# Gated cross-attention block with a routed expert layer: rows sorted by expert through DRAM, two of eight experts computed

## The diff under test

The pipeline has four stages and covers attention and routing alone. For each pair the router's ranks are turned into places: TensorE counts with three matmuls how many rows went to each expert before, and VectorE works out two target rows for each row. Four indirect DMAs, issued by GpSimd, scatter each row twice (once for each chosen expert, with its weight and its home index behind it, 260 words) into a list in DRAM that is sorted by expert. After the last pair a table of 136 tiles is made (128 rows each, 8 of them for the parts that fill up), and the blank ends are stored. Then two more loops run, one after the other. The first goes over the 136 tiles: load 128 rows, transpose, split, one expert's bias matmul and six matmuls with 256 columns, silu, scale by the weight, scatter back home with an indirect DMA. The second goes over the 32 pairs: load the two results of each row, add them on GpSimd, combine, add the residual (kept in SBUF for all pairs), store. Several buffers share memory between the loops.

```diff
...
+    ROW = C + 4
+    REGION = NSEQ * T + P
+    NT = 2 * NSEQ + NE
+    UNROLL = 8
+    SLOTS = 8
...
+        sorted_rows = nc.dram_tensor("sorted_rows", [NE * REGION + NE * P, ROW], F32).ap()
+        routed_rows = nc.dram_tensor("routed_rows", [2 * NSEQ * T, C], F32).ap()
...
-            pairs = [i - k for k in range(5)]
+            pairs = [i - k for k in range(4)]
...
+            sp.wait_ge(scattered, 64 * NPAIR)
+            sp.wait_ge(table_ready, 1)
+            sp.wait_ge(blank_ready, 2)
+            ends = load_ints(end_row[0:1, :], (NE - 1) * REGION + NSEQ * T)
+            for e in range(NE):
+                for k in range(1 if e < NE - 1 else NE + 1):
+                    sp.dma_start(sorted_rows[bass.ds(ends[e] + k * P, P), :], blank[:]).then_inc(blank_stored, 16)
+            sp.wait_ge(blank_stored, 16 * (2 * NE))
...
+            def tiles(i):
+                rows = load_ints(tile_row[0:1, bass.ds(i * UNROLL, UNROLL)], NE * REGION + (NE - 1) * P)
+                for j in range(UNROLL):
+                    wait_alone(sp, st_done, 8 * i + j - 7)
+                    wait_alone(sp, returned[j], 16 * i)
+                    sp.dma_start(xs[:, j, :], sorted_rows[bass.ds(rows[j], P), :]).then_inc(xs_loaded[j], 16)
...
+            def load_parts(p, b, n):
+                wait_alone(sp, mix_ready, p - 1)
+                for k in range(2):
+                    sp.dma_start(parts[:, b, k], routed_pairs[k, p]).then_inc(parts_loaded[b], 16)
+
+            def pairs(i):
+                for b in range(2):
+                    load_parts(2 * i + b, b, i)
+                    if not (isinstance(i, int) and i == 0):
+                        p = 2 * i + b - 2
+                        wait_alone(sp, y_ready, p + 1)
+                        sp.dma_start(out_pairs[p], y[b]).then_inc(y_stored[b], 16)
...
-            def expert_unit(p, e):
-                f, s = divmod(e, 2)
...
-                wait(pe, silu_ready, 8 * p + e - 1)
-                mm(bank[:, :], bias_sel[:], ebias[:, f * 512:(f + 1) * 512], start=True, stop=False)
-                terms = [(l[:, kc, s, :], r[:, kc, 2 * f:2 * f + 2, :])
-                         for kc in range(KC) for l, r in ((x2T_hi, ew_hi), (x2T_hi, ew_lo), (x2T_lo, ew_hi))]
-                for n, (l, r) in enumerate(terms):
-                    last = mm(bank[:, :], l, r, start=False, stop=n == len(terms) - 1)
-                last.then_inc(e_done, 1)
...
+            def count_members(p):
+
+                pe.wait_ge(member_ready, p + 1)
+                wait(pe, value_step, 2 * p)
+                if isinstance(p, int) and p == 0:
+                    pe.wait_ge(setup_step, 3)
+                both = member[:].rearrange("p s e -> p (s e)")
+                first = member[:, 0, :].unsqueeze(1).broadcast_to([P, 2, NE])
+                mm(CB[:, 0:2 * NE], before[:], both, start=True, stop=False, skip_group_check=True)
+                mm(CB[:, NE:3 * NE].rearrange("p (s e) -> p s e", s=2), every[:], first, start=False, stop=False,
+                   skip_group_check=True)
+                mm(CB[:, 2 * NE:3 * NE], every[:], member[:, 1, :], start=False, stop=True,
+                   skip_group_check=True).then_inc(before_done, 1)
...
+            def transpose_rows(i, j):
+
+                pe.wait_ge(xs_loaded[j], 16 * (i + 1))
+                wait(pe, sTl_ready, 8 * i + j - 3)
+                for kc in range(KC):
+                    last = nc.tensor.transpose(TS[j % 4][:, kc * P:(kc + 1) * P], xs[:, j, kc * P:(kc + 1) * P], ident)
+                last.then_inc(st_done, 1)
+
...
+            def expert_tile(t, j, offset):
+
+                at = bass.ds(offset, C)
+                pe.wait_ge(sTl_ready, t + 1)
+                wait(pe, silu_ready, t - 3)
+                bank = ES[j % 4][:, 0:C]
+                mm(bank, bias_sel[:], ebias[:, at], start=True, stop=False)
+                terms = [(l[:, j % 4, kc, :], r[:, kc, at])
+                         for kc in range(KC) for l, r in ((sT_hi, ew_hi), (sT_hi, ew_lo), (sT_lo, ew_hi))]
+                for n, (l, r) in enumerate(terms):
+                    last = mm(bank, l, r, start=False, stop=n == len(terms) - 1)
+                last.then_inc(e_done, 1)
+
...
+            def tiles(i):
+                offsets = load_ints(tile_expert[0:1, bass.ds(i * UNROLL, UNROLL)])
+                for j in range(UNROLL):
+                    transpose_rows(i, j)
+                    if not (isinstance(i, int) and i == 0 and j < 2):
+                        expert_tile(8 * i + j - 2, (j - 2) % UNROLL, offsets[j])
+
+            run_tiles(pe, tiles)
...
-            def silu(p, e):
-                act.wait_ge(e_done, 8 * p + e + 1)
-                wait(act, acc_step, 16 * p + 4 * (e // 2 - 1))
-                nc.scalar.activation(act_e[:, e % 4, :, :], E[e % 2][:, :].rearrange("p (f c) -> p f c", f=2),
-                                     ACT.Silu).then_inc(silu_ready, 1)
+            def rows_hi(i, j):
+                t = 8 * i + j
+                act.wait_ge(st_done, t + 1)
+                wait(act, e_done, t - 3)
+                nc.scalar.activation(sT_hi[:, j % 4, :, :], TS[j % 4][:, 0:C].rearrange("p (k t) -> p k t", k=KC),
+                                     ACT.Copy).then_inc(sTh_ready, 1)
+
+            def silu(t, j):
+                act.wait_ge(e_done, t + 1)
+                wait(act, scaled_ready, t - 3)
+                nc.scalar.activation(act_e[:, j % 4, :], ES[j % 4][:, 0:C], ACT.Silu).then_inc(silu_ready, 1)
...
-            def fetch_silu(p):
-                nc.scalar.activation(table[:, 1:2], table[:, 0:1], ACT.Silu)
-
-            def fetch_exp(p):
-                nc.scalar.activation(table[:, 1:2], table[:, 0:1], ACT.Exp)
...
-            def accumulate(p, f):
-
-                dve.wait_ge(silu_ready, 8 * p + 2 * f + 2)
-                if f == 0:
-                    wait(dve, mt_done, p)
-                for j in range(2):
-                    for s in range(2):
-                        n = 16 * p + 4 * f + 2 * j + s
-                        w = w_tok[:, s, 2 * f + j:2 * f + j + 1]
-                        term = act_e[:, (2 * f + s) % 4, j, :]
-                        if f == 0 and j == 0:
-                            ins = v.tensor_scalar(mix[:, s, :], term, w, None, ALU.mult)
-                        else:
-                            dve.wait_ge(acc_step, n - 1)
-                            ins = v.scalar_tensor_tensor(out=mix[:, s, :], in0=term, scalar=w,
-                                                         in1=mix[:, s, :], op0=ALU.mult, op1=ALU.add)
-                        ins.then_inc(acc_step, 1)
...
+            def copy_row(p):
+                dve.wait_ge(xn2_ready, p + 1)
+                v.tensor_copy(x_row[:, 1, :, 0:C], xn2).then_inc(xn2_copied, 1)
...
+            def router_slots(p):
+
+                dve.wait_ge(before_done, p + 1)
+                v.tensor_tensor(values[:, 0], CB[:, 0:2 * NE].rearrange("p (s e) -> p s e", s=2),
+                                base[:].unsqueeze(1).broadcast_to([P, 2, NE]), ALU.add).then_inc(value_step, 1)
+                dve.wait_ge(value_step, 2 * p + 1)
+                v.tensor_tensor(base[:], CB[:, 2 * NE:3 * NE], base[:], ALU.add).then_inc(value_step, 1)
+                dve.wait_ge(chosen_ready, p + 1)
+                n = 2 * NE
+                v.tensor_tensor(picked[:].rearrange("p v k s e -> p v k (s e)"),
+                                values[:].rearrange("p v s e -> p v (s e)").unsqueeze(2).broadcast_to([P, 2, 2, n]),
+                                chosen[:].rearrange("p k s e -> p k (s e)").unsqueeze(1).broadcast_to([P, 2, 2, n]),
+                                ALU.mult).then_inc(picked_ready, 1)
+                dve.wait_ge(picked_ready, p + 1)
+                v.tensor_reduce(pick[:].rearrange("p v k s -> p (v k s)"),
+                                picked[:].rearrange("p v k s e -> p (v k s) e"), AX_X, ALU.add).then_inc(pick_ready, 1)
+                dve.wait_ge(pick_ready, p + 1)
+                dve.wait_ge(xn2_copied, p + 1)
+                v.tensor_copy(slot[:].rearrange("p (k s) -> p k s", k=2), pick[:, 0])
+                v.tensor_copy(x_row[:, :, :, C], pick[:, 1]).then_inc(row_ready, 1)
...
+            def rows_lo(i, j):
+                t = 8 * i + j
+                dve.wait_ge(sTh_ready, t + 1)
+                v.tensor_tensor(sT_lo[:, j % 4, :, :], TS[j % 4][:, 0:C].rearrange("p (k t) -> p k t", k=KC),
+                                sT_hi[:, j % 4, :, :].bitcast(F32), ALU.subtract).then_inc(sTl_ready, 1)
+
+            def scale(t, i, j):
+                dve.wait_ge(silu_ready, t + 1)
+                slot_reused(dve, returned, i, j, 4)
+                v.tensor_scalar(scaled[:, j % 4, :], act_e[:, j % 4, :], xs[:, j, C:C + 1], None, ALU.mult
+                                ).then_inc(scaled_ready, 1)
...
-            def keep_x1(p):
-                pool.wait_ge(xn2_ready, p + 1)
```

(195 more changed lines are left out.)

421 lines of the change are left out of this document (210 added, 211 removed).

## The computation

```python
x = x + tanh(g_xattn) * xattn(layernorm(x), ctx, ctx)       # 16 heads of 16, causal
t = layernorm(x)                                            # [64, 128, 256]
probs = softmax(einsum('bsh,eh->bse', t, gate_w))           # 8 experts
top2_w, top2_idx = top_k(probs, 2)
expert_out = silu(einsum('nh,edh->ned', t, expert_w) + expert_b)
mixed = sum(take(expert_out, top2_idx) * top2_w)            # two of the eight
x = x + tanh(g_ffn) * einsum('bsh,dh->bsd', mixed, combine_w)
```

## Baseline

| what | value |
|---|---|
| time, median of 3 runs (lowest to highest) | 1314.42 us (1314.04 to 1316.35) |
| span of the profiled execution | 1320.4 us (no other time of that execution is given) |
| mean granted TensorE clock | 0.945 of full speed |
| PE busy | 1240.8 us, 94% |
| VectorE (DVE) busy | 1037.2 us, 79% |
| ScalarE (ACT) busy | 922.8 us, 70% |
| GpSimd (POOL) busy | 588.0 us, 45% |
| DMA | 37.78 MB, mean 29 GB/s |

### Profiler output for the unedited kernel

The page is one execution under the profiler, slowest core; times in us unless marked ns, Lnnn a source line. Parts: engine busy times, 40 slices in busy tenths (PEclk is TensorE's granted clock), DMA queues, the critical chain, the costliest instruction groups (busy, mean ns, idle before and its releaser), DMA issues.

```text
span 1320.4 us, 31753 instructions
## 1 busy us (share of the span) xinstructions
PE 1240.8 (94%) x9176; PEld 1057.5 (80%) x9270; DVE 1037.2 (79%) x3994; ACT 922.8 (70%) x2192; POOL 588.0 (45%) x968
## 2 busy tenths in 40 slices
PE   4899999999999999999999999999999999999986
PEld 3788888888888888888888887888888888888874
DVE  3668778878888878888878888778887888788773
ACT  3677667777777777777678777677776677767653
POOL 4544345544444545445444444454543454444410
PEclk9789899989999989999999999899998999899897
DMA  5100100100000000100110000000010001010000
GB/s 152 38 25 17 33 16 32 32 16 32 32 16 32 32 32 16 32 32 16 32 32 29 18 32 26 22 32 32 16 32 19 28 32 32 16 32 17 9 9 16
DMA packets 39789, 37.78 MB, mean 29 GB/s; under 512 B 3257, under 2 KB 39761, under 8 KB 39761
## 3 DMA queue, kind: packets, MB, share of 16 engines
q1 hardware_dynamic: 39760, 37.43, 9.0%
HBM read 29.02 MB, written 8.39 MB: 28 GB/s over the span
## 4 chain that ended last, share of the span: by engine, by line
PE 82%; issue 8%; DVE 6%; ACT 1%; DVEq 1%; POOL 1%; DMA 0%; SPq 0%; POOLq 0%; ACTq 0%
PE bank L439 22%; PE bank L393 15%; PE bank L379 11%; PE bank L401 10%; PE bank L370 9%; PE bank L361 6%; PE bank L421 2%; PE bank L435 2%; PE bank L503 2%; DVE mix L918 2%; PE bank L422 2%; DVE oT_lo L818 2%; DVE o_sum L897 1%; PE bank L510 1%; DMA w_nat<-in_L_ffn_combine_w_dram 0%
## 5 line engine op out<-in xcount | busy, mean ns | idle before, releaser
L642 ACT ACTIVATE e_q<-neg_s,neg_max 128x128 f32<-128x128 f32 x1024 | 322.3, 393 | 29.3 <-DVE neg_max L873 29.3
L918 DVE SCALAR_TENSOR_TENSOR mix<-act_e,w_tok,mix 128x256 f32<-128x256 f32 x448 | 266.2, 651 | 6.0 <-ACT act_e L659 6.0
L873 DVE CUSTOM_DVE_ANT_0 neg_s<-bank,cst 128x128 f32<-128x128 f32 x1024 | 232.6, 283 | 25.5 <-ACT e_q L642 18.6
L439 PE MATMUL bank<-ew_hi,x2T_hi 128*128 128x512 f32 x512 | 251.3, 491 | 0.0
L880 DVE TENSOR_TENSOR e_lo<-bank,e_hi 128x512 f16<-128x512 f32 x256 | 175.9, 687 | 86.1 <-ACT e_hi L649 84.8
L649 ACT ACTIVATE e_hi<-bank 128x512 f16<-128x512 f32 x256 | 152.6, 596 | 107.6 <-PE bank L401 107.5
L659 ACT ACTIVATE act_e<-bank 128x512 f32<-128x512 f32 x256 | 152.1, 595 | 80.0 <-PE bank L439 79.1
L439 PE MATMUL bank<-ew_hi,x2T_lo 128*128 128x512 f32 x512 | 203.2, 397 | 0.0
L439 PE MATMUL bank<-ew_lo,x2T_hi 128*128 128x512 f32 x512 | 202.2, 395 | 0.0
L393 PE MATMUL bank<-k_hi,q_hi 32*128 32x256 f32 x512 | 170.8, 349 | 2.3 <-POOL q_lo L1133 1.5
L1077 POOL TENSOR_SCALAR k_round<-k 128x512 fp32r<-128x512 f32 x32 | 19.9, 623 | 334.5 <-ACT k L705 334.5
(11 more groups left out here) (139 smaller groups left out, 2835.4 us busy)
## 6 DMA issues: line engine op xcount, KB each, us to landing
x_in<-in_x_dram SPq DMA_DIRECT2D x32, 256.0 KB, 2.7
c_in<-in_ctx_dram SPq DMA_DIRECT2D x32, 256.0 KB, 2.9
x_res<-in_x_dram SPq DMA_DIRECT2D x32, 256.0 KB, 2.9
out_dram<-y SPq DMA_DIRECT2D x32, 256.0 KB, 2.1
w_nat<-in_L_ffn_expert_w_dram SPq DMA_DIRECT2D x8, 256.0 KB, 5.1
w_nat<-in_L_xattn_wq_dram SPq DMA_DIRECT2D x1, 256.0 KB, 5.1
w_nat<-in_L_xattn_wk_dram SPq DMA_DIRECT2D x1, 256.0 KB, 5.4
w_nat<-in_L_xattn_wv_dram SPq DMA_DIRECT2D x1, 256.0 KB, 5.6
```

The costliest lines, as they stand in the source:

```text
L439: last = mm(bank[:, :], l, r, start=False, stop=n == len(terms) - 1)
L642: last = nc.scalar.activation(e_q[:, u % 4, j, :], neg_s[:, u % 2, j, :], ACT.Exp, bias=neg_max[:, u, j:j + 1], scale=-1.0)
L873: last = v.tensor_tensor_reduce(neg_s[:, u % 2, j, :], S[u % 2][:, j * P:(j + 1) * P], causal, -1.0, 3.4e38, ALU.add, ALU.min, accum_out=n ...
L918: ins = v.scalar_tensor_tensor(out=mix[:, s, :], in0=term, scalar=w, in1=mix[:, s, :], op0=ALU.mult, op1=ALU.add)
```

## Forecast, written ahead of the run

The prediction took the attention step to be bound by four engines with 20 to 23 us each in fixed orders, 28.5 us a step. Attention 990 + table 20 + tiles 245 + last loop 109 = 1364, about 1370 us, range 1225 to 1490.

## On the chip

Slower: a run takes 80.8% more time than it did.

The changed kernel takes 2381.97 us (median of 4 runs, 2378.80 to 2386.18) against 1315.38 us before (4 runs, 1314.04 to 1321.14). The ratio is 1.808, with a 95% interval from 1.800 to 1.816.

What follows compares the result with a forecast made beforehand.

Steps and rivals of the forecast that it cites:

- the attention phase: Attention and routing before the tile loop: 45 us of start, 32 steps and 35 us of fill, 990 us.
- The change takes 13.7 us of experts out of TensorE's step.: Attention step: the experts' 13.7 us of TensorE a pair leave it, and TensorE keeps about 21 us.
- VectorE 23, ScalarE 20, GpSimd 23 us a pair.: Attention step: work left on these engines, from 31.7, 28.2 and 18.2 us before; no engine has slack.
- TensorE's 21 us: Attention step: TensorE's work a pair once experts and combination are out, about 21 us.
- I estimate 28.5 us a step.: Attention step: length with four engines at 20 to 23 us each, in fixed orders; 28.5 us.
- the router's chain: Attention step: the router's long chain of small hops inside one step; no separate size given.
- the missing filler: Attention step: no expert work is left to fill the waits; no separate size given.
- Table and blank rows: Between attention phase and tile loop: making the tile table and storing blank rows, 20 us.
- a tile: Tile loop: TensorE 1.1 us, but indirect DMA, DMA round trips and register loading make it about 1.8 us; 245 for 136.
- a pair of the last loop: Last loop: 3.4 us by GpSimd's addition, the loads and the chain through the combination; 109 us for 32.
- GpSimd's indirect DMA: Attention step and tile loop: each put at an addition's 1.3 us, or more in the tile loop; no row prices it.

## Afterwards

### Why the prediction was wrong

The direction was right, the size was not: 1370 us with a range up to 1490 were forecast, and 2382 came out. Of the 1012 us between them 931 lie in the attention phase (990 forecast, 1921 measured).

**The main cause.** The change also reorders the pieces of the attention step on TensorE, ScalarE and VectorE (the excerpt of the diff does not show it): score units and transposes alternate, and a pair's last scores move to the end of the step. A step then takes 59.1 us, where the kernel before took 39.2 us with all experts in it. With the old order of the step put back on these three engines, the count of a pair moved into the next step, and everything else of the change kept, the kernel takes 1713.5 us: the new order, with the count inside it, costs 668 of the 1067 us. The other 399 us are work that no longer overlaps. In that run attention, routing and table take 1273 us up to the first load of a tile, only about 41 us less than the whole kernel before, and the tile loop and the last loop add 439 us behind it.

**"The change takes 13.7 us of experts out of TensorE's step."** The busy time was read rightly, but the inference from it, that TensorE's time is the step's time, was wrong. The kernel before without its expert matmuls took 1318.18 us beside 1318.25 us with them: the granted clock fell from 0.97 to 0.75. Expert matmuls had stood in TensorE's waits and had kept its clock up. In the changed kernel with the old order, 64 useless matmuls a step in their place cost 0.5%, at a clock of 1.00 instead of 0.73. So taking this work off TensorE gained nothing, though the engine was 94% busy and made up 82% of the chain that ended last:

```profile
PE 82%; issue 8%; DVE 6%; ACT 1%; DVEq 1%; POOL 1%; DMA 0%; SPq 0%; POOLq 0%; ACTq 0%
```

With the experts gone from every engine and the routing added, the old order still takes 37.5 us a step, 1.7 less than before.

**"VectorE 23, ScalarE 20, GpSimd 23 us a pair."** These terms held: 25.0, 21.4 and 21.9 us measured. TensorE's 21 us became 36.6 at a clock of 0.61; the prediction left the clock out. With the old order put back it was 28.7 us a step at a clock of 0.73.

**"I estimate 28.5 us a step."** This is the step that failed: 59.1 us were measured. It added some 5 us of waiting to the busiest engine's 23 instead of following the order of the waits. The prediction named the router's chain and the missing filler, and priced them too low. The new order puts the pair's last scores at the step's end; GpSimd's split of the next pair's keys and queries may start only then, and in GpSimd's fixed order the router's counting stands behind it. TensorE waits 10.9 us a step there (349.1 us). With the count moved into the next step and nothing else the kernel took 2270.6 us; the wait moved to the split queries (188.7 us), only 111 us were won, and VectorE still waited 647.1 us for scores. The waits point to how far the scores run ahead for the larger part: VectorE waits 603.6 us for scores in the changed kernel and 5.5 us with the old order. How the 668 us divide between the score order and the other moves of that order was not tried by parts.

**The low clock.** It is not the main cause: the old order takes 37.5 us a step at a clock of 0.73, and a full clock won nothing there. Filling the one long wait with matmuls left the time at 2387.4 us; the clock fell again in what was left of the wait, so that run does not price the clock. With the count moved and seven waits filled the clock was 0.90 and the kernel took 2156.2 us, 114 us less than with the count moved alone. What the filler itself cost in that run is not known, so the low clock may be worth more than that in the new order. The Trainium skill, "TensorE: Matmul & The Clock Gate" (Part 1), says that the throttled state is the default and that activity releases it. The traces agree: a clock of 0.97 at 96% busy, 0.61 at 62%.

**The loops behind the attention.** Table and blank rows were forecast at 20 us and took 20; a tile at 1.8 us and took 2.0 (270 us for 136); a pair of the last loop at 3.4 us and took 5.2 (167 us). Together 457 us against 374: right in kind, 83 us short. GpSimd's indirect DMA, put at 1.3 us or more, keeps the engine busy for 0.99 us. The Trainium skill, "Perfetto Trace Analysis" (DMA Instruction — SWDGE (GPSIMD)), says that such an instruction's interval ends when the last descriptor is generated, not when the data has moved; the trace agrees, with 2.7 us from issue to landing for the scatter home. In the last loop GpSimd waits 120.2 us for the two loaded parts, which SyncE issues behind the store of an earlier pair; that this order makes up the 1.8 us a pair was read from the trace and not tried.

**The scatters and slots** that the change adds to a step are not what made it slow: with the old order the step holds them all in 37.5 us.

**Open.** What sets 37.5 us in the old order, where TensorE is busy 77% at a clock of 0.73, or 95% at 1.00 with useless matmuls, and VectorE 69%, is not settled. Neither is what set the 39.2 us before: with the expert matmuls left out the step took 39.6 us.

### What to carry to other kernels

Before work is taken off the busiest engine, leave it out of the old kernel and time that: here the matmuls were worth nothing, and the run would have shown it before the kernel was rebuilt. When work is moved out of a pipeline, what it used to overlap with does not come back by itself: price the moved work in full. Price the new step by its order of waits rather than by the busiest engine and a margin: each engine works in its fixed order, and a buffer of one pair can be refilled only after the last use of it. When an order is rewritten, keep the producers of short units, such as scores, several units ahead of what consumes them, or time the new order by itself first.

### What the runs showed of the hardware

The granted clock can hide a large change of TensorE's work: some 12 us of matmuls a step were left out of one kernel and added to another, and the kernels' times differed by 0.1 us (clock 0.97 with them, 0.75 without) and by 8 us (1.00 with them, 0.73 without). A wait of 1.37 us inside a stretch that was otherwise full left it at 1.00; a wait of 2.06 us in a stretch with many others was followed by 0.50. In the order of the change, with the count in the next step, 77 matmuls a step that nobody reads made the kernel 5% faster (clock 0.90 against 0.62).
